# Token-major query and key projections in the first layer, and integers taken from the low half-word of a float in the third, in a six-layer Perceiver kernel

## What was changed

In the first layer the projections of q and k come out with tokens on the partitions: one matmul of 512 columns per half of the features, against Wq and Wk side by side, instead of sixteen of 128 columns. The swapped copies of the weights are gone; VectorE reads the partner half-head by its address, in groups of 4 elements. The rotated tile is then turned by four TensorE transposes and copied out to q and k by one ScalarE instruction per tile. The first two turns of the loop are unrolled.

In the third layer the rounding adds one constant that leaves the integer plus 1536 as a half-precision number in the low half of the float; TensorE turns those halves, read with a stride of two, and ScalarE subtracts 1536 while it empties PSUM. The second VectorE instruction of each rounding is gone.

```
-        wqk = sb("a_wqk", [P, 4, KT, HID])
+        wqk = sb("a_wqk", [P, 2, KT, HID])
...
+            def turned_out(t, j):
+                act.wait_ge(rT_psum.sem, rT_psum.at(t, 1))
+                act.activation(qk_all[:, :, :, tile_cols(t)],
+                               ps[:, RT_BANK[j], :].rearrange("p (w m q) -> p w m q", w=2, m=KT), ACT.Copy)\
+                    .then_inc(qk_out.sem, 1)
...
             def rotate(t, j):
 
                 dve.wait_ge(qk_psum.sem, qk_psum.at(t, 1))
+                if not (isinstance(t, int) and t < 2):
+                    dve.wait_ge(rT_psum.sem, rT_psum.at(t - 1, 0))
                 rope_link.at(t)
-                for k, dst in ((0, q_all), (1, k_all)):
-                    dve.wait_ge(rope_done.sem, rope_done.at(t, k))
-                    bank = QK_BANK[j][k]
-                    dve.tensor_tensor(t1[:, :].rearrange("p (m q) -> p m q", q=S),
-                                      ps[:, bank, 0:HID].rearrange("p (m q) -> p m q", q=S),
-                                      spread(rope[:, 0, :], 1, HID // S), ALU.mult).then_inc(rope_link.sem, 1)
-                    rope_link.n += 1
-                    rope_link.link(dve, dve.tensor_tensor(t2[:, :].rearrange("p (m q) -> p m q", q=S),
-                                                          ps[:, bank, HID:512].rearrange("p (m q) -> p m q", q=S),
-                                                          spread(rope[:, 1, :], 1, HID // S), ALU.mult))
-                    dve.tensor_tensor(dst[:, :, tile_cols(t)], t1[:, :].rearrange("p (m q) -> p m q", m=KT),
-                                      t2[:, :].rearrange("p (m q) -> p m q", m=KT), ALU.add)\
-                        .then_inc(rope_done.sem, 1)
+                src = ps[:, QK_BANK[j], :].rearrange("p (h e) -> p h e", e=D0)
+                half = D0 // 2
+                dve.tensor_tensor(t1[j][:, :, :], src, spread(rope[:, 0, :], 1, 2 * G0 * HA), ALU.mult)\
+                    .then_inc(rope_link.sem, 1)
+                rope_link.n += 1
+                dve.wait_ge(rope_done.sem, rope_done.at(t, 0))
+                for to, at in ((0, half), (half, 0)):
+                    ins = dve.tensor_tensor(t2[:, :, to:to + half], src[:, :, at:at + half],
+                                            spread(rope[:, 1, to:to + half], 1, 2 * G0 * HA), ALU.mult)
+                    if to == 0:
+                        ins.then_inc(rope_link.sem, 1)
+                        rope_link.n += 1
+                rope_link.link(dve, ins)
+                dve.tensor_tensor(t1[j][:, :, :], t1[j][:, :, :], t2[:, :, :], ALU.add).then_inc(rope_done.sem, 1)
                 rope_link.end()
...
-                for w in range(4):
-                    for m in range(KT):
-                        for k in range(KT):
-                            col = (w % 2) * HID + m * P
-                            ins = pe.matmul(ps[:, QK_BANK[j][w // 2], col:col + P],
-                                            lhsT=wqk[:, w, k, m * P:m * P + P],
-                                            rhs=xnT[:, j, k, :], start=(k == 0), stop=(k == KT - 1))
+                for k in range(KT):
+                    ins = pe.matmul(ps[:, QK_BANK[j], :].rearrange("p (w c) -> p w c", w=2), lhsT=xnT[:, j, k, :],
+                                    rhs=wqk[:, :, k, :], start=(k == 0), stop=(k == KT - 1))
                 ins.then_inc(qk_psum.sem, 1)
...
+            def turn_rotated(t, j):
+                pe.wait_ge(rope_done.sem, rope_done.at(t, 1))
+                if not (isinstance(t, int) and t < 2):
+                    pe.wait_ge(qk_out.sem, qk_out.at(t - 1, 0))
+                flat = t1[j][:, :, :].rearrange("p h e -> p (h e)")
+                for m in range(2 * KT):
+                    ins = pe.transpose(ps[:, RT_BANK[j], m * P:m * P + P], flat[:, m * P:m * P + P], ident[:, :])
+                ins.then_inc(rT_psum.sem, 1)
...
+            with pe.Fori(1, NT // 2 - 1) as i:
                 for j in range(2):
                     turn_x(i * 2 + (j + 2), j)
                     queries_keys(i * 2 + (j + 1), 1 - j, first=False)
+                    turn_rotated(i * 2 + j, j)
             queries_keys(NT - 1, 1)
-            pe.wait_ge(rope_done.sem, rope_done.at(NT, 0))
+            turn_rotated(NT - 2, 0)
+            turn_rotated(NT - 1, 1)
+            pe.wait_ge(qk_out.sem, qk_out.at(NT, 0))
...
-        nx = sb("c_nx", [P, 2, HID], BF16)
+        nx = sb("c_nx", [P, 2, HID])
...
-                act.activation(nhT[:, :, :], ps16[:, 5, :].rearrange("p (k c) -> p k c", k=FK), ACT.Copy)\
+                act.activation(nhT[:, :, :], psh[:, 5, :].rearrange("p (k c) -> p k c", k=FK), ACT.Identity,
+                               bias=shift_down[:, 0:1], scale=PACK)\
                     .then_inc(nhT_ready.sem, 1)
...
-                for k in range(2):
-                    ins = dve.tensor_scalar(xg[:, k, :], xg[:, k, :], sq[:, k:k + 1], MAGIC, ALU.mult, ALU.add)
-                link.link(dve, ins)
...
-                dve.tensor_scalar(nx[:, :, :], xg[:, :, :], MAGIC, 127.0, ALU.subtract, ALU.min)\
-                    .then_inc(nx_ready.sem, 1)
+                for k in range(2):
+                    ins = dve.tensor_scalar(nx[:, k, :], xg[:, k, :], sq[:, k:k + 1], MAGIC_MARK, ALU.mult, ALU.add)
+                ins.then_inc(nx_ready.sem, 1)
...
-                tlink.link(dve, dve.tensor_scalar(flat, flat, hm[:, 6:7], MAGIC, ALU.mult, ALU.add))
                 if not (isinstance(t, int) and t == 0):
                     dve.wait_ge(nhT_psum.sem, nhT_psum.at(t - 1, 1))
-                dve.tensor_scalar(nh[:, :], flat, MAGIC, 127.0, ALU.subtract, ALU.min).then_inc(nh_ready.sem, 1)
+                dve.tensor_scalar(nh[:, :], flat, hm[:, 6:7], MAGIC_MARK, ALU.mult, ALU.add).then_inc(nh_ready.sem, 1)
...
-                    ins = pe.transpose(ps16[:, 5, k * P:k * P + P], nh[:, k * P:k * P + P], ident16[:, :])
+                    ins = pe.transpose(psh[:, 5, k * P:k * P + P], nh_low[:, 2 * k * P:2 * (k + 1) * P:2], identh[:, :])
```

More of the change, by code:

```diff
@@ L217, in adapter_attention @@
         wo = sb("a_wo", [P, KT, HID])
-        rope = sb("a_rope", [P, 2, S])
+        rope = sb("a_rope", [P, 2, D0])
         hmask = sb("a_hmask", [P, HA])
@@ L227, in adapter_attention @@
         xnT = sb("a_xnT", [P, 2, KT, P])
-        q_all = sb("a_q", [P, KT, B * S])
-        k_all = sb("a_k", [P, KT, B * S])
+        qk_all = sb("a_qk", [P, 2, KT, B * S])
+        q_all, k_all = qk_all[:, 0, :, :], qk_all[:, 1, :, :]
         v_self = sb("a_vself", [P, NT, HID])
         v_tail = sb("a_vtail", [P, KT, B])
-        t1 = sb("a_t1", [P, HID])
-        t2 = sb("a_t2", [P, HID])
+        t1 = [sb(f"a_t1{j}", [P, 2 * G0 * HA, D0]) for j in range(2)]
+        t2 = sb("a_t2", [P, 2 * G0 * HA, D0])
         oT_all = sb("a_oT", [P, KT, B * S])
@@ L258, in adapter_attention @@
         xn_ready, xT_psum, xT_ready = shared("xn_ready", 1, NT), shared("xT_psum", 1, NT), shared("xT_ready", 1, NT)
-        qk_psum, rope_done = shared("qk_psum", 1, NT), signal("a_rope_done", 2)
+        qk_psum, rope_done = shared("qk_psum", 1, NT), signal("a_rope_done")
+        rT_psum, qk_out = signal("a_rT_psum"), signal("a_qk_out")
         vs_psum, vs_ready = signal("a_vs_psum"), signal("a_vs_ready")
-        rope_link = chain("a_rope_link", 4)
+        rope_link = chain("a_rope_link", 3)
         ctx_loaded = [shared(f"ctx_loaded{j}", 16, B // 2) for j in range(2)]
@@ L278, in adapter_attention @@
         ot_ready, y_psum = shared("ot_ready", 1, NT), shared("y_psum", 1, NT)
-        QK_BANK = ((1, 2), (3, 4))
+        QK_BANK, RT_BANK = (1, 2), (3, 4)
         VS_BANK, VT_BANK = (5, 6), 5
@@ L315, in pool @@
             eng.wait_ge(w_loaded.sem, w_loaded.at(1, 0))
-            eng.wait_ge(rope_done.sem, rope_done.at(NT, 0))
+            eng.wait_ge(qk_out.sem, qk_out.at(NT, 0))
             def copies(b, j, first=False):
@@ L371, in scalar @@
                     self_values(i * 2 + (j + 1), 1 - j)
+                    turned_out(i * 2 + j, j)
             self_values(NT - 1, 1)
+            turned_out(NT - 2, 0)
+            turned_out(NT - 1, 1)
             def keys_out(b, j, m, first=False):
@@ L491, in vector @@
             dve.wait_ge(w_loaded.sem, w_loaded.at(1, 0))
-            with dve.Fori(0, NT // 2 - 1) as i:
+            for j in range(2):
+                norm_out(j + 2, j)
+                rotate(j, j)
+            with dve.Fori(1, NT // 2 - 1) as i:
                 for j in range(2):
@@ L624, in tensor @@
             queries_keys(0, 0, first=True)
-            with pe.Fori(0, NT // 2 - 1) as i:
+            for j in range(2):
+                turn_x(j + 2, j)
+                queries_keys(j + 1, 1 - j, first=False)
+                turn_rotated(j, j)
+            with pe.Fori(1, NT // 2 - 1) as i:
                 for j in range(2):
@@ L640, in keys @@
                 for k in range(KT):
```

(21 more changed lines are left out.)

## What the kernel has to compute

```
q = split_heads(hidden_states @ Wq, q_len)
k = split_heads(hidden_states @ Wk, q_len)
v = split_heads(hidden_states @ Wv, q_len)
q = q * cos + _rotate_half(q) * sin
k = k * cos + _rotate_half(k) * sin
```

```
def _act_quant(x):
    scale = 127.0 / jnp.clip(jnp.max(jnp.abs(x), axis=-1, keepdims=True), 0.0001, None)
    y = jnp.clip(jnp.round(x * scale), -128, 127) / scale
    return x + jax.lax.stop_gradient(y - x)

def _linear_bit(x, w, g):
    xq = _act_quant(_rmsnorm(x, g))
    wq = _ternary_quant(w)
    return jnp.einsum('bsd,od->bso', xq, wq)
swish = jax.nn.silu(_linear_bit(x, w1, g1))
x_v = _linear_bit(x, w2, g2)
h = swish * x_v
return _linear_bit(h, w3, g3)
```

## The kernel as it stood

| | |
|---|---|
| Median of 3 executions | 2212.43 us (2210.38 to 2217.92) |
| The profiled execution's own time | 2201.77 us |
| Span in the profile | 2199.9 us, 46351 instructions |
| Busy, TensorE matmul / weight load | 1756.2 us (80%) / 1288.7 us (59%) |
| Busy, VectorE / ScalarE / GpSimd | 1611.8 us (73%) / 1183.2 us (54%) / 600.7 us (27%) |
| The chain that ended last, by engine | PE 46%; DVE 22%; ACT 14%; issue 13% |
| VectorE TENSOR_TENSOR, 128x512 f32 from PSUM (line 2664, another layer) | 691 ns each |
| VectorE TENSOR_TENSOR, 128x256 f32 from PSUM (line 474) | 424 ns each |
| VectorE TENSOR_SCALAR for xn, 128x256 (line 165) | 410 ns each |
| ScalarE copy, 128x512 f32 from PSUM (line 1624, another layer) | 584 ns each |

### Profiler output for the unedited kernel

The page is one execution under the profiler, slowest core; times in us unless marked ns, Lnnn a source line. Parts: engine busy times, 40 slices in busy tenths (PEclk is TensorE's granted clock), DMA queues, the critical chain, the costliest instruction groups (busy, mean ns, idle before and its releaser), DMA issues.

```text
span 2199.9 us, 46351 instructions
## 1 busy us (share of the span) xinstructions
PE 1756.2 (80%) x14186; PEld 1288.7 (59%) x14186; DVE 1611.8 (73%) x4372; ACT 1183.2 (54%) x3306; POOL 600.7 (27%) x734
## 2 busy tenths in 40 slices
PE   6999999999999877666569889898997888624653
PEld 6877777777777655433346666666675666522331
DVE  4588888888888746689848888878883788733554
ACT  1255656565666434344427666766665666423552
POOL 0022222222222100011114444434341444353221
PEclk9999999999999999868879999999999899756776
DMA  2011111111111150110021222222111000001113
GB/s 102 6 30 30 28 32 28 32 28 32 27 32 27 30 122 1 43 61 1 0 67 40 59 70 60 63 58 62 30 31 37 12 12 12 11 23 42 44 44 131
DMA packets 119516, 87.66 MB, mean 40 GB/s; under 512 B 76991, under 2 KB 95746, under 8 KB 118532
## 3 DMA queue, kind: packets, MB, share of 16 engines
q1 hardware_dynamic: 116484, 80.26, 13.9%
q0 software_dynamic: 2944, 6.37, 0.8%
HBM read 72.60 MB, written 12.21 MB: 39 GB/s over the span
## 4 chain that ended last, share of the span: by engine, by line
PE 46%; DVE 22%; ACT 14%; issue 13%; POOL 2%; DMA 1%; DVEq 1%; ACTq 1%; SPq 0%; POOLq 0%
PE ps L641 4%; PE ps L663 3%; PE ps L650 3%; PE ps L679 3%; PE ps L709 3%; PE ps L612 3%; PE ps L1900 3%; PE ps L2774 2%; PE ps L1828 2%; ACT a_pr L393 2%; PE ps L978 2%; DVE d_ks L1697 2%; PE ps L1879 2%; PE ps L1838 1%; ACT d_pr L1631 1%
## 5 line engine op out<-in xcount | busy, mean ns | idle before, releaser
L393 ACT ACTIVATE a_pr<-ps,a_nm 128x257 f32<-128x257 f32 x512 | 238.1, 473 | 172.9 <-DVE a_nm L508 172.9
L516 DVE COPY a_pT<-ps 128x512 f32<-128x512 f32 x256 | 170.2, 686 | 59.9 <-PE ps L679 59.4
L1651 ACT ACTIVATE d_pr<-d_st,d_nm 128x257 f32<-128x257 f32 x256 | 128.1, 502 | 126.7 <-DVE d_nm L1760 125.4
L508 DVE TENSOR_REDUCE a_nm<-ps 128x2 f32<-128x514 f32 x256 | 174.8, 683 | 0.0
L329 POOL TENSOR_TENSOR a_sf<-a_sf,a_ratio 128x256 f32<-128x256 f32 x64 | 39.4, 616 | 472.9 <-DVE a_ratio L537 472.9
L679 PE MATMUL ps<-ident,a_pr 128*128 128x128 f32 x1024 | 159.0, 278 | 0.0
L1879 PE MATMUL ps<-d_kc,d_qc 128*128 128x257 f32 x512 | 141.1, 398 | 15.0 <-DVE d_vc L1736 14.9
L679 PEld LDWEIGHTS ps<-ident,a_pr 128*128 128x128 f32 x1024 | 120.6, 144 | 25.7 <-issue 12.7
L641 PE MATMUL ps<-a_cT,a_wqk 128*128 128x257 f32 x512 | 132.8, 381 | 2.9 <-DVE a_k L481 1.7
L1559 POOL TENSOR_TENSOR d_kc<-d_kc,d_ks 128x257 f32<-128x257 f32 x64 | 60.2, 941 | 266.8 <-ACT d_dist L1616 132.8
L650 PE MATMUL ps<-a_wvg,a_cT 128*128 128x256 f32 x512 | 127.6, 392 | 0.0
(11 more groups left out here) (385 smaller groups left out, 4573.2 us busy)
## 6 DMA issues: line engine op xcount, KB each, us to landing
a_cT<-in_ctx SPq DMA_DIRECT2D x64, 257.0 KB, 2.6
d_cT<-in_ctx SPq DMA_DIRECT2D x64, 257.0 KB, 2.8
f_wf<-in_f_w SPq DMA_DIRECT2D x24, 512.0 KB, 3.7
a_vbd<-a_vself SPq DMA_DIRECT2D x256, 8.0 KB, 1.8
d_lp<-d_pr SPq DMA_DIRECT2D x256, 0.5 KB
e_vb<-e_vs SPq DMA_DIRECT2D x256, 8.5 KB, 1.8
f_yab<-f_y_store SPq DMA_DIRECT2D x16, 256.0 KB, 5.4
c_wf<-in_c_w SPq DMA_DIRECT2D x3, 1024.0 KB, 7.3
```

The source lines that it names most:

```text
L393: ins = act.activation(pr[j][:, g, :], ps[:, S_BANK[u % 2] + k, S:LK], ACT.Exp, bias=nm[j][:, g:g + 1], accum_out=ssum[j][:, 0, g:g + 1])
L508: dve.tensor_reduce(nm[j][:, 2 * u:2 * u + 2], ps[:, s0:s0 + 2, S:LK], AX.X, ALU.max, negate=True).then_inc(max_ready.sem, 1)
L516: dve.tensor_copy(pT[u][:, :, :, :], ps[:, T_BANK[u % 2], :].rearrange("p (g c q) -> p g c q", g=2, c=2))\
L1651: ins = act.activation(pr[j][:, g, :], st[u][:, k, :], ACT.Exp, bias=nm[u][:, k:k + 1], accum_out=sm[j][:, g:g + 1])
```

## On the chip

New time over old: 0.9851, so faster.

| | before | after |
|---|---|---|
| Median of 4 executions | 2211.4 us | 2178.68 us |
| The profiled execution's own time | 2201.77 us | 2179.2 us |
| Span in the profile | 2199.9 us | 2177.2 us |

The ratio is 0.9851, with an interval of 0.9822 to 0.988: 33 us less, between 26.5 and 39.4. The two profiled executions differ by only 22.7 us, because that of before, at 2201.77 us, was shorter than any of that kernel's timed executions (2203.06 to 2222.57 us). A later comparison of the same two kernels, over other executions, gave 0.9839 (0.9802 to 0.9875), 35.6 us less.

A forecast was written before the change was run, and what follows sets the result against it. TensorE was taken to bound the projection stage and VectorE the third layer. From 2212.4 us, 12 and 16.5 us were taken off, giving 2184 us, within 2173 to 2198 eight times in ten.

The forecast's parts named there:

- Both terms: Net savings forecast for the first layer's projection stage, 12 us, and for the third layer, 16.5 us.
- the one rate of 1.65 ns a column: Projection stage: 4.66 us of TensorE over 2,816 columns, matmuls and transposes alike, used to cost the new tile.
- 3.81 us a tile: Projection stage after the change: 2,304 columns streamed by TensorE, 0.85 us less a tile, 13.6 us over 16 tiles.
- a net gain of 12 us: Projection stage: 13.6 us saved over 16 tiles, less some 1.5 us for the longer end of the stage.
- The tail behind the last rotation: End of the projection stage: four transposes, a ScalarE copy of about 0.58 us and hand-overs, some 1.5 us.
- VectorE was held to stay under TensorE: Projection stage: VectorE's work would be about 2.6 us a tile plus some gaps, still less than TensorE's.
- the discount: Third layer: 2 us off the 18.5 us gain, since TensorE may not follow in tiles folding the fourth layer's weights.
- Two instructions of 694 and 421 ns with their links: Third layer: removing these from VectorE saves some 1.15 to 1.2 us a tile, 18.5 us over 16 tiles.
- emptying PSUM with a bias costs what it cost: Third layer: ScalarE's emptying with a bias should cost what it costs now, so no time was added.
- The way to the other side: Half-speed grouped reads and strided transposes lose 10 us in projection, third layer's gain eaten: 2222 us; chance of slower 0.02.

## Looking back

### Why the prediction was right in the total and wrong in its split

The main cause of the 33 to 36 us is two separate savings on two engines. In the first layer's projection stage TensorE's time per tile of 128 tokens fell from 4.66 to 3.24 us: the matmuls for q and k take 1.72 us instead of 3.57, and the four added transposes take 0.44. The stage is 21.6 us shorter; with this part of the change alone the kernel measured 13.3 and 20.3 us faster in two samples (intervals 8.6 to 17.9 and 14.4 to 26.3). In the third layer VectorE lost two instructions per tile, of 694 and 421 ns, and the layer went from 173.5 to 155.0 us; this part alone measured 17.7 us (11.7 to 23.7). With VectorE's two instructions put back into the changed kernel, and everything else left as changed, the third layer took 175.6 us. The two parts alone add up to 31.0 or 38.0 us, by the sample taken for the first; together they measured 33 and 35.6.

**The total.** Forecast were 2184 us, 28.4 less, in a range of 2173 to 2198; measured 2178.7 and, in the later sample, 2175.3. That is right, with luck in it. Both terms were too small: by the layers' own traces they are worth 39 to 45 us, 11 to 16 more than forecast. Part of that did not arrive in the total (see below), for which the forecast had no term, and so the total came closer than its terms.

**First layer: mechanism right, size wrong.** The step that failed is the one rate of 1.65 ns a column for every TensorE instruction. It gave 3.81 us a tile and a net gain of 12 us; the trace shows 3.24 us and 21.6 us at the stage's end. A column of a float matmul takes 1.68 to 1.74 ns, a column of a float transpose 0.86: 0.22 us for the two turns of x, 0.44 us for the four of the rotated tile, and 0.87 us for eight, when those four were done twice. Six transposes a tile at the mean rate make 1.27 us, at their own 0.66, and those 0.6 us in each of 16 tiles are what was missing. The chain before had it: 0.22 us stood there for 256 columns of turns, 0.87 us for 512 of matmul. Its counts show where the factor of two lies: sixteen float matmuls stand there as 32 instructions, two transposes as 2, and each instruction of 128 columns takes 0.11 us. A float matmul leaves two instructions in the trace, a float transpose one. Taken step by step, with 1.70 ns for a matmul column, the new tile is 1.74 + 0.87 + 0.44 + 0.22 = 3.27 us. The Trainium skill, in "TensorE: Matmul & The Clock Gate", section "Terms", says that trn2's transpose mode is four times as fast for FP32, without saying than what. The trace agrees in direction, but against a float matmul it shows a factor of two per column, and the measured factor is the one that the sum of 3.27 us goes by.

**What else was said of that stage.** Wide matmuls also save a little by their width: sixteen of 128 columns took 0.223 us each, 2,048 columns in 3.57 us or 1.74 ns each, two of 512 take 1.72 us or 1.68 ns each. The sixteen took eight times the weight loads, busy 72.8 of 76 us in that stage, and yet only 4% more time a column: the loads ran almost wholly alongside the matmuls. The tail behind the last rotation was put at 1.5 us: 0.67 us of transposes, 0.61 of copy and some 0.1 of hand-overs are 1.4 us, right. VectorE was held to stay under TensorE at 2.6 us a tile plus gaps: it does, waiting 10.2 us for the projections in 45 us of the stage.

**Third layer: right, and the discount was not needed.** Two instructions of 694 and 421 ns with their links, 1.15 to 1.2 us a tile, made 18.5 us; the traces show 18.5 to 19.6 us (173.5 and 174.4 before, 155.0 and 154.8 after). The 2 us taken off, since TensorE might not follow in tiles that also fold weights, did not come: TensorE's wait for the rounded values fell from 27.1 us in 14 tiles to 18.9 in 15 and was not used up.

**ScalarE's copies do cost more.** The prediction said that emptying PSUM with a bias costs what it cost. With the bias, read from a column of SBUF, a copy of 512 elements takes 94 ns more (588 to 682) and one of 1,024 takes 89 more (1024 to 1113). The copies also read half-precision values instead of bfloat16 now and scale them, which no run takes apart from the bias. The Trainium skill, in "ScalarE: Activation LUTs", section "What ACT_TABLE_LOAD costs", gives about 93 ns for each such operand, and the trace agrees. It costs little here, because VectorE bounds the layer: with VectorE's two instructions put back and the longer copies left in, the layer was only 1.2 to 2.3 us above the kernels with the old copies. Between the rounded values and its next need of their product, VectorE has other work to do, and its wait for that product was 2.4 us in 140.

**The way to the other side did not come.** The fear was that VectorE's reads in groups of 4 elements and the strided transposes run at half speed. Reads of PSUM in groups of 4 floats took 413 ns for 128x256, ordinary ones 414 and 424; eight turns of half-words with a stride of two took 0.64 us, eight packed ones 0.63 before.

**Why not the whole of the layers' gains.** By layer the gains are 20.6 to 25.0 us and 18.5 to 19.6 us, 39 to 45 together, and 33 to 36 us are measured. Much of what differed in untouched layers between the first two traces is not the change's: the unchanged kernel itself, traced twice, took 152.9 and 156.7 us for its second layer and 283.9 and 290.9 for its sixth. A rest is left: three traces (the changed kernel twice, and once with its transposes doubled) show 604.2 us for the fourth layer and 214.3 to 214.4 for the fifth, where the six others show 599.6 to 602.5 and 211.5 to 212.7. That is 2 to 5 us and 2 to 3 us, where the gap between the layers' gains and the total is 3 to 12 us and the total's own interval some 6 to 8 us to either side. Near the fourth layer's start, in equal windows, the changed kernel and the kernel before read (us, then busy us of PE, PEld, DVE, ACT and POOL with their instructions, granted clock, DMA share, GB/s), and below them a shorter window of the changed kernel:

```profile
1094.00:1119.00 25.00, 14.59 (x55) 11.76 (x56) 13.84 (x29) 1.49 (x5) 8.21 (x8) 0.59 0.32 111
1119.00:1144.00 25.00, 23.30 (x152) 17.78 (x152) 21.72 (x77) 17.99 (x53) 11.53 (x12) 0.93 0.16 34
```

```profile
1129.20:1154.20 25.00, 14.18 (x61) 11.52 (x61) 14.49 (x32) 1.50 (x5) 8.81 (x8) 0.66 0.35 120
1154.20:1179.20 25.00, 23.22 (x157) 17.39 (x156) 23.51 (x80) 19.04 (x58) 11.72 (x12) 1.00 0.16 33
```

```profile
1124.50:1127.50 3.00, 3.00 (x13) 2.62 (x13) 1.72 (x9) 2.37 (x8) 1.42 (x2) 0.50 0.03 0
```

The clock has two levels here, 1.2 GHz (0.50) and 2.4 GHz (1.00). In the changed kernel it rises to the higher 48.5 us after the layer's start, before at 45.5, and then falls back for 3.4 us at 1124.4 (the third block), which is all of the 0.93. In the 6.8 us between rise and fall TensorE was busy 4.7 us; in the 6.8 us after the rise before, 5.1, and there the clock stayed. Fewer instructions get done in the same time: 207 matmuls in the 50 us instead of 218. That second fall, of 3.4 us each time, stands in all four traces with one-instruction rounding in the third layer and in none of the five with two; with VectorE's two instructions put back into the changed kernel the fourth layer read 0.66 and 1.00 again and took 602.2 us. So it goes with the third layer's change. But it isn't the whole: the kernel with only the third layer changed has it too, and took 601.4 us. How the change brings it about, and what makes the rest, no run here tells; it stays open.

### What to carry to other kernels

Cost each kind of instruction by its own step of the chain: one mean rate over matmuls and transposes hid 9 us here, though the rows to tell them apart were at hand. Where one engine bounds a stage, count its instructions and their durations; what is added elsewhere (90 ns on each ScalarE copy) cost at most 2 us in a layer of 155, and what is added on the bounding engine counts in full (doubling the four transposes lengthened the tile from 3.24 to 3.67 us). Two traces of the same unchanged kernel differed by 13 us in layers two to six, so trace the unchanged kernel twice before giving such a difference a cause.

### What the hardware showed that was not expected

- A 128x128 float transpose took 0.109 us of TensorE in a full queue, a float matmul of 128 columns 0.223 us, as two instructions.
- The same kernel, traced twice, differed by 17.6 us (2199.9 and 2217.5 us) at mean granted clocks of 0.909 and 0.901, with 7.0 us of it in the sixth layer, 4.3 in the first and 3.8 in the second.
- Durations of untouched layers fall on a few values rather than spread evenly: the second layer took 156.7 or 156.8 us in five of the nine traces and 151.7 to 155.4 in the others.
